# A gated cross-attention and mixture-of-experts block: the shared expert's outputs added by plain accumulating DMAs, index copies left out, loops written out

**Profiler page.** How to read it: one execution, slowest core, us unless ns; L and a number is a source line. 1 busy time by engine, 2 the same in 40 slices (tenths; PEclk the granted TensorE clock), 3 DMA queues, 4 the chain that set the end, 5 groups by cost and what they waited for, 6 DMA issues and landing times.

```text
span 510.6 us, 9678 instructions
## 1 busy us (share of the span) xinstructions
PE 460.4 (90%) x2861; PEld 282.3 (55%) x2862; DVE 237.0 (46%) x421; ACT 222.8 (44%) x369; POOL 191.9 (38%) x254
## 2 busy tenths in 40 slices
PE   5659999999899599886999999999999999999980
PEld 3325556565556266543566666666666666666650
DVE  3575959586789984454122222222222222222220
ACT  2755868686565255543233333333333333333320
POOL 1560111111132832224444444444444444544431
PEclk9998999999999799999799999999999999999997
DMA  5945322222768377775444444444444444444433
GB/s 178 339 153 186 122 85 82 82 91 78 233 188 212 106 198 181 200 191 106 92 80 88 84 83 83 82 82 82 82 82 82 82 82 82 82 82 82 83 41 42
DMA packets 38422, 59.65 MB, mean 117 GB/s; under 512 B 4736, under 2 KB 22592, under 8 KB 38400
## 3 DMA queue, kind: packets, MB, share of 16 engines
q0 software_dynamic: 11040, 24.65, 27.8%
q1 hardware_dynamic: 27360, 34.70, 20.8%
HBM read 36.27 MB, written 23.07 MB: 116 GB/s over the span
## 4 chain that ended last, share of the span: by engine, by line
PE 54%; DMA 19%; issue 7%; DVE 6%; ACT 5%; POOL 3%; SPq 2%; POOLq 1%; DVEq 0%; ACTq 0%
DMA out_rows<-y,idx_s 16%; PE bank L1111 9%; PE bank L1114 9%; PE bank L1112 9%; PE bank L970 7%; PE bank L1122 5%; PE bank L1123 5%; PE bank L1124 5%; DVE W L746 2%; POOL W L474 1%; DVE negmax L721 1%; DMA stage<-in_L_ffn_Wd_s 1%; DMA xg<-x2n_rows,idx_g 1%; DMA x2n_rows<-W 1%; ACT W L518 1%
## 5 line engine op out<-in xcount | busy, mean ns | idle before, releaser
L447 POOL DMA_INDIRECT out_rows<-y,idx_s x55 | 91.8, 1669 | 170.1 <-ACT y L602 119.2
L1111 PE MATMUL bank<-W,xT 128*128 x312 | 95.3, 313 | 1.1 <-issue 1.0
L1112 PE MATMUL bank<-W,xT 128*128 x312 | 95.3, 313 | 0.0
L602 ACT ACTIVATE y<-bank,wcol 128x512 f32<-128x512 f32 x55 | 37.8, 687 | 101.0 <-DMA out_rows<-y,idx_s 58.5
L922 DVE TENSOR_TENSOR h<-bank,silu_g 128x352 f32<-128x352 f32 x55 | 28.7, 523 | 104.4 <-ACT silu_g L607 104.4
L607 ACT ACTIVATE silu_g<-bank 128x352 f32<-128x352 f32 x55 | 25.5, 464 | 116.8 <-PE bank L1114 116.7
L926 DVE TENSOR_TENSOR hT<-bank,hT 128x384 f16<-128x384 f32 x55 | 30.6, 557 | 90.2 <-ACT hT L611 90.0
L1114 PE MATMUL bank<-W,xT 128*128 x312 | 72.0, 313 | 0.0
L1122 PE MATMUL bank<-W,hT 128*128 (+1 forms) x165 | 64.1, 389 | 7.7 <-DVE hT L926 7.7
L1123 PE MATMUL bank<-W,hT 128*128 (+1 forms) x165 | 63.9, 387 | 0.0
L1124 PE MATMUL bank<-W,hT 128*128 (+1 forms) x165 | 63.5, 385 | 0.0
(11 more groups left out here) (142 smaller groups left out, 764.9 us busy)
## 6 DMA issues: line engine op xcount, KB each, us to landing
stage<-in_L_ffn_Wg SPq DMA_DIRECT2D x16, 352.0 KB, 3.1
stage<-in_L_ffn_Wu SPq DMA_DIRECT2D x16, 352.0 KB, 4.0
W<-in_x SPq DMA_DIRECT2D x4, 1024.0 KB, 7.4
stage<-in_L_ffn_Wd SPq DMA_DIRECT2D x16, 256.0 KB, 4.5
out_rows<-W SPq DMA_DIRECT2D x16, 256.0 KB, 2.1
x2n_rows<-W SPq DMA_DIRECT2D x16, 256.0 KB, 2.0
W<-in_ctx SPq DMA_DIRECT2D x4, 512.0 KB, 5.2
stage<-in_L_ffn_Wd SPq DMA_DIRECT2D x16, 96.0 KB, 5.4
```

The lines of the kernel that those rows point to most:

```text
L447: g.indirect_dma_start(out, bass.IndirectOffsetOnAxis(ap=idx_s[:, i:i + 1], axis=0), y[:, i, :], None, compute_op=ALU.add).then_inc(s_sc, 16)
L602: a.activation(y[:, i, :], PY[:, :], ACT.Copy, scale=wcol[:, bass.ds(n, 1)]).then_inc(s_y, 1)
L1111: t.matmul(bank[:, 0:H], hi, gu_w(off, HI, m, c), start=(c == 0), stop=False)
L1112: t.matmul(bank[:, 0:H], hi, gu_w(off, LO, m, c), start=False, stop=False)
```

**Starting point.**

- three runs: 512.7, 510.02, 511.6 us, median 511.6
- span of the profiled execution: 510.6 us; no separate time of it is recorded, and its span lies 1.0 us under the median
- TensorE busy: 460.4 us, 90%
- VectorE, ScalarE, GpSimd busy: 237.0, 222.8, 191.9 us
- TensorE's granted clock: 0.973 of full speed

**Computes.**

```python
x = x + tanh(g_xattn) * attention_mix(layernorm(x), ctx)
x2n = layernorm(x)
shared = silu(x2n @ Wg_s) * (x2n @ Wu_s) @ Wd_s
logits = x2n @ Wr + br + rb
w = normalised weights of the 2 best of 8 experts, by sigmoid(logits)
routed = sum over e of w[e] * (silu(x2n @ Wg[e]) * (x2n @ Wu[e]) @ Wd[e])
x = x + tanh(g_ffn) * (shared + routed)
```

**Change tried.** The adds of the shared expert's outputs (blocks 0 to 15) go to known rows, so they become plain DMAs with an adding write (`add_shared`); each waits for its `y` alone. The completions are counted by two semaphores, one for each `y` buffer. `scatter(16)` waits until all 16 adds have landed, and every later scatter for the one before it, as before. Indirect DMAs read their index columns directly from `tgt` and `tok`; the copies are gone. The loops of all engines are written out. The logits of all 16 row groups keep columns of their own in `LG`, and VectorE scales and biases them once, in `biased_logits`. The wait for the store of the padding rows (`s_pad`) moves on GpSimd from ahead of the first add to ahead of the first gather.

```diff
-        tgt = sb("tgt", [P, NB], U32)
+        tgt = sb("tgt", [P, NR], U32)
...
-        s_sc = sem("s_sc")
+        s_sc = [sem("s_sc_0"), sem("s_sc_1")]
...
+        def all_landed(eng, s, n):
+            for i in range(2):
+                eng.wait_ge(s[i], 16 * ((n + 1 - i) // 2))
...
-            def gather(n, i):
+            def gather(n):
+                i = n % 2
                 need(pool, s_xt, n - NT - 1)
-                g.tensor_copy(idx_g[:, i:i + 1], tok[:, bass.ds(n - NT, 1)]).then_inc(s_idxg, 1)
-                wait_apart(pool, s_idxg, n - NT + 1)
                 g.indirect_dma_start(xg[:, i, :], None, x2n_rows,
-                                     bass.IndirectOffsetOnAxis(ap=idx_g[:, i:i + 1], axis=0)).then_inc(s_xg[i], 16)
-
-            def scatter(n, i):
-                g.tensor_copy(idx_s[:, i:i + 1], tgt[:, bass.ds(n, 1)]).then_inc(s_idxs, 1)
-                pool.wait_ge(s_idxs, n + 1)
-                need(pool, s_sc, 16 * n)
-                wait_apart(pool, s_y, n + 1)
-                g.indirect_dma_start(out, bass.IndirectOffsetOnAxis(ap=idx_s[:, i:i + 1], axis=0), y[:, i, :],
-                                     None, compute_op=ALU.add).then_inc(s_sc, 16)
+                                     bass.IndirectOffsetOnAxis(ap=tok[:, n - NT:n - NT + 1], axis=0)).then_inc(s_xg[i], 16)
+
+            def add_shared(n):
+                pool.wait_ge(s_y, n + 1)
+                g.dma_start(out[n * P:(n + 1) * P, :], y[:, n % 2, :], accum_op=ALU.add).then_inc(s_sc[n % 2], 16)
+
+            def scatter(n):
+                if n == NT:
+                    all_landed(pool, s_sc, NT)
+                else:
+                    pool.wait_ge(s_sc[(n - 1) % 2], 16 * ((n - 1) // 2 + 1))
+                pool.wait_ge(s_y, n + 1)
+                g.indirect_dma_start(out, bass.IndirectOffsetOnAxis(ap=tgt[:, n - NT:n - NT + 1], axis=0), y[:, n % 2, :],
+                                     None, compute_op=ALU.add).then_inc(s_sc[n % 2], 16)
...
-                need(act, s_sc, 16 * (n - 1))
-                a.activation(y[:, i, :], PY[:, :], ACT.Copy, scale=wcol[:, bass.ds(n, 1)]).then_inc(s_y, 1)
+                need(act, s_sc[n % 2], 16 * (n // 2))
+                a.activation(y[:, i, :], PY[:, :], ACT.Copy, scale=wcol[:, n:n + 1]).then_inc(s_y, 1)
...
-            with act.Fori(0, B - 2) as b:
+            for b in range(B - 2):
                 step(b, b + 1, b + 2)
...
-                dst = LG[:, q * E:(q + 1) * E]
+                dst = LG[:, (NQ * b + q) * E:(NQ * b + q + 1) * E]
```

More of the change, by code:

```diff
@@ L373, in _ @@
             load_ctx(3)
-            with sp.Fori(1, B - 1) as b:
+            for b in range(1, B - 1):
                 store(b)
@@ L382, in _ @@
             stage_routed(1, 1)
-            with sp.Fori(2, E) as e:
+            for e in range(2, E):
                 for k in range(2):
@@ L463, in _ @@
             all_stored(pool, s_st_x2, B - 1)
-            pool.wait_ge(s_pad, 16)
             LEAD = 4
[L466 to L469, removed]
-                    scatter(2 * r + i, i)
+            for n in range(POS_BLOCK):
+                add_shared(n)
             pool.wait_ge(s_b1h, 1)
@@ L658, in _ @@
             act.wait_ge(s_route, 1)
-            with act.Fori(PEELED // 2, NT // 2 - 1) as r:
-                for k in range(2):
-                    blk(2 * r + 1 + k, 1 - k)
-                    convert(r + 1, k, r + 3)
+            for n in range(PEELED, NT - 1):
+                blk(n, n % 2)
+                routed_half(n + 1)
             blk(NT - 1, 1, turn=True)
-            with act.Fori(NT // 2, (NB - 1) // 2) as r:
-                for i in range(2):
-                    blk(2 * r + i, i, turn=True)
+            for n in range(NT, NB - 1):
+                blk(n, n % 2, turn=True)
             blk(NB - 1, 0)
@@ L940, in _ @@
                 convert(SHARED_AT, k, s_shh[k], 0)
-            with dve.Fori(0, B - 2) as b:
+            for b in range(B - 2):
                 step(b, b + 1, b + 2)
@@ L952, in _ @@
                 routed_half(n + 1)
-            with dve.Fori(PEELED // 2, NT // 2 - 1) as r:
-                for k in range(2):
-                    blk(2 * r + 1 + k)
-                    convert((r + 1) * SLOT, k, s_cvh, 2 * r + 2 + k)
+            for n in range(PEELED, NT - 1):
+                blk(n)
+                routed_half(n + 1)
             blk(NT - 1, turn=True)
-            with dve.Fori(NT // 2, (NB - 1) // 2) as r:
-                for i in range(2):
-                    blk(2 * r + i, turn=True)
+            for n in range(NT, NB - 1):
+                blk(n, turn=True)
             blk(NB - 1)
@@ L1161, in _ @@
             pe.wait_ge(s_wrl, 1)
-            with pe.Fori(0, B - 2) as b:
+            for b in range(B - 2):
                 step(b, b + 1, b + 2)
@@ L1169, in _ @@
                 shared_blk(n, positions if n == POS_BLOCK else table_rows if n == TAB_BLOCK else None)
-            with pe.Fori(PEELED // 2, NT // 2 - 1) as r:
-                for k in range(2):
-                    shared_blk(2 * r + 1 + k)
+            for n in range(PEELED, NT - 1):
+                shared_blk(n)
             shared_blk(NT - 1, lambda: turn_x(NT, 0, 1))
```

66 lines of the change are left out of this document (22 added, 44 removed).

**Outcome.** Change in run time: -3.5%.

| | before | after |
|---|---|---|
| median of four runs each, on one chip | 512.15 us (510.02 to 513.72) | 494.02 us (492.82 to 495.36) |
| profiled execution: span | 510.6 us | 491.1 us (its own time 492.82) |
| TensorE busy | 460.4 us, 90% | 455.0 us, 93% |
| GpSimd busy | 191.9 us | 155.3 us |
| granted clock | 0.973 | 0.981 |

The ratio is 0.9645, with a 95% interval of 0.9614 to 0.9676: 18.1 us by the medians where 13.65 were forecast.

What follows compares the result with a forecast made beforehand. TensorE was taken as full in the routed stage and held up in the shared stage by GpSimd's serial waits. Gains 7.2 + 3.0 + 0.85 + 1.4 + 1.2 = 13.65 us gave span 496.9, forecast 497.9 us, range 492.5 to 504.

Steps and rivals of the forecast that it cites:

- The first gather: Gap from block 15 to 16: the gather, now behind only `add_shared(12)`, comes early enough; 7.2 us gained.
- the pace: Shared blocks 10 to 15: with `y`'s buffers free in time, six blocks take 36.6 us instead of 39.63; 3.0 us gained.
- the waits in series on GpSimd: Shared stage: landing, issue, landing hold up `y`'s buffers a little in each block, and the first gather by much, once.
- the scatter's numbers: Plain adds, absent from the trace, assumed like scatters: 1.6 us to issue, 4.5 to 10.0 to landing, median 4.7.
- The copies: Index copies on GpSimd, costed at nothing since it is busy 111.67 of 238 us in the routed stage.
- The routing products: Block 5: GpSimd is free earlier, so its products, the `eoff` write and TensorE's wait end earlier; 0.85 us gained.
- Loops: Loops written out: 1.4 us from two turns in the routed stage, 1.2 us in the attention.
- Staging: Rival, shared stage: weight staging sets the pace, so it stays at 6.6 us a block; about 501.3 us, chance 0.15.
- The routed chain: Rival, routed stage: gather packets overlap the scatter's, and later landings make scatters the chain; 521 us or between, chance 0.07.
- Instruction supply: Rival, written-out loops: fetching more instruction pieces stalls 14 times at 0.69 us, 9.7 us in all; 507.6 us, chance 0.06.
- Slow adds: Rival, shared stage: plain adds take 14 us to land, so 12 blocks cost 15.6 us more; about 513.5 us, chance 0.03.

Runs made afterwards that it cites:

- the loops alone: The kernel before with every `Fori` loop written out as a Python loop and nothing else changed: 506.07 us, ratio 0.9922.
- the adds in series: The changed kernel with each plain shared add again waiting for the landing of the one before; run twice: 491.92 us (ratio 0.9621) and 493.55 us (0.9687).
- the kernel with scatters without a wait: The changed kernel with its shared adds issued as scatters by an index tile, without waiting for the landing before: 490.54 us, ratio 0.9600.

**Why the prediction was right in its sum, and where it was wrong.**

**The first gather (7.2, measured 7.45) and the pace (3.0, measured 3.52)** came as foretold: the gather at 220.36, ahead of the 225 named, no wait for `xg`, and `silu(15)` 36.11 us behind `silu(9)` where 36.6 stood. The pace's base of 6.1 was a little high, since blocks alternate between 6.10 and 5.93. The add ahead of the gather was issued 8.6 us before TensorE turned to the rows (219.19 to 227.82), not "some 12". What was wrong is the cause given. About 1.1 us of the pace are turns of TensorE's loop over blocks 9 to 14, which the prediction put at nothing: its loops were those of the attention and the routed stage. For the rest "the waits in series on GpSimd" were taken for the whole of it, and the plain DMA got "the scatter's numbers", so no part in it. With the waits put back and the plain adds kept, two series lose 1.4 and 1.6 us of the median; with scatters and no wait nothing is lost; with both, 5.9 us. The scatter's median of 4.7 us to landing, over all 55, was also the wrong row for this stage: scatters in the changed kernel's shared stage landed in 5.6 us in the median, the plain adds in 5.4.

**Of the gap at block 16**, about 3 us belong to neither part. With the loops alone 1.35 of them are gone (12.90). For the other 1.65 the rows offer the index copy: it moved the gather 0.8 us back (2.66 against 1.85 behind its scatter), into VectorE's conversion, and there it took 3.17 us instead of 1.03. The copies were forecast at nothing, for the routed stage, and that holds; at this one place, beside a serial chain, they seem not to have been free. That is argued from rows and not shown: the copies were put back only without the chain, and two executions of the adds in series differ by 3.4 us at this gap (10.17 and 6.81).

**The routing products (0.85, measured 3.78)** are the step that failed. The prediction said that "the products, the write of `eoff` and TensorE's wait end as much earlier" as the add is issued earlier, with a write "near 6.5 us". The write took 1.65. It is no shift: the products no longer wait for an issue to end, and VectorE gets in between them. Moving one issue back there costs 4.3 us by medians; what it is about the issue stays open, as said above. The Trainium skill bears on this in "SBUF — State Buffer", section "Who interferes with whom": VectorE and GpSimd share a pair of ports under an exclusive lock, and against a VectorE instruction in a mode that uses both pairs, which `tensor_scalar` can enter, whichever engine issues first has the shared pair for its whole instruction. The trace agrees where the write, a `tensor_scalar`, ends with the first product (1.65 us); that it used such a mode no run shows. In the stalled kernels it waited for three products (7.05), which that rule for one instruction does not give.

**Loops** measured 1.46 in the routed stage (forecast 1.4) and 1.85 in the attention (1.2, bounds 0 to 2.5), of which 1.6 are seen with the loops alone; the 1.1 at the pace come on top. The tail's 0.61 was not in the sum: it is the last scatter's hand-over without a copy.

**The rivals.** Staging: `convert` of ScalarE never waited for a load, and the pace fell below 6.1. The routed chain: the gather now starts 1.92 us behind the scatter (245.00 to 246.92; the rival had 1.0 to 1.6), and the scatters landed in 4.5/4.7/4.9 us. By the rule of the Trainium skill that a DMA engine takes the descriptors of one ring in their order ("DMA: Bandwidth & Descriptors", "Queues, rings and completion order") nothing was to be lost; the trace agrees, at 4.7, though the gather came less close than the rival feared. Instruction supply: 26 pieces on TensorE's queue, and TensorE busy for all of 239.00 us. Slow adds: 6.6 us to landing at worst.

So the sum of 13.65 fell short of the trace's 18.7 by 5.0 us: 2.9 of them the products, 0.65 the attention, 0.6 the tail, 0.5 the pace and 0.25 the gather.

**What to carry to other kernels.**

A chain of transfers in series matters only where its link is longer than the stage's pace: shortening the link and dropping the wait are then two ways to the same gain, and their gains don't add. Where two engines hold each other up, look at when the holder can start and what it waits behind on its own queue, and not only at the operation that is late, and try the order before reckoning the stall as a shift. Count the turns of every loop that a change writes out. Read a median for a transfer from the stage where it will run, not from all its instances.

**What the runs showed of the hardware that was not expected.**

- Three products on GpSimd held one operation of VectorE for 7.05 to 7.73 us (9.21 for a conversion of 2.42) in the five kernels where the issue of a DMA, plain or indirect, still had to end after their input was ready and they started 0.86 to 1.29 us late. They held it for 1.65 us in the eight where they started 0.08 to 0.12 us behind their input, among them one with a fill of 0.10 us ahead and one with an issue that had ended 0.03 us before.
- A gather's issue that began while VectorE was in a weight conversion ended 0.9 us after it: the gather of before (237.95, 3.17 us) and that of the kernel with scatters without a wait (219.19, 3.01 us, conversion from 218.88 to 221.31). Begun before the conversion, it took 1.03 (227.11 against 227.49). A scatter's issue beside an operation of VectorE (172.30 in the kernel with scatters, the operation from 170.37 to 174.30) took 3.43 us instead of 1.55, while a plain add's at the same place took its usual 0.87 (172.04 in the first kernel with adds in series, the operation from 170.31 to 174.24).
- TensorE's clock behind the stall at block 7 fell to 0.50, the lower of its two levels (1.2 of 2.4 GHz), in some executions (172 to 174 us of the changed kernel) and stayed at 1.00 in others (the kernel with scatters), each time after the same wait of TensorE for VectorE, 2.20 and 2.21 us. The gap to block 7 was 10.36 with the fall and 8.85 without, but the next block took 5.85 and 7.19, so that the fall cost 0.2 us in the end. Over the eight kernels with a write of 1.65 us, `silu(6)` to `silu(8)` took 16.21 to 16.38 with the fall and 15.93 to 16.04 without.
